# A mixed feed-forward kernel: the order of TensorE's products within a chunk, and of the first mix

## What was changed

In the steady chunk TensorE's order becomes: turn of the coefficients, lora half 0, down half 0 and up half 1 of chunk i-2, lora half 1, convolution of chunk i-1, down half 1, base. The turn of z moves from in front of base into it, behind its second step. ScalarE and VectorE follow: the second gelu half comes behind the first output copy, and the bias additions of z behind the second lora half. In the head, the mix of chunk 1 comes in front of the rest of chunk 0's base, its scores come after two steps of the last part of the base and not at its end, and VectorE adds the bias to chunk 1's y before it forms x1 of chunk 0's first half.

```diff
--- before.py
+++ after.py
@@ -444,17 +444,17 @@
                 scores_exp(i)
 
             def chunk(i, more=True):
-                if there(i - 2):
-                    gelu(i - 2, 1)
                 for g in range(NG):
                     keep_x(i, g)
                 h_high(i, 0)
                 if there(i - 2):
-                    for f in range(NF):
-                        out_tiles(i - 2, f)
+                    out_tiles(i - 2, 0)
+                    gelu(i - 2, 1)
+                h_high(i, 1)
+                if there(i - 2):
+                    out_tiles(i - 2, 1)
                 for n in range(2):
                     z_out(i - 1, n)
-                h_high(i, 1)
                 for g in range(NG):
                     x1_out(i - 1, g)
                 if more:
@@ -579,12 +579,12 @@
                 coef_turned(i)
                 h_full(i, 0)
                 h_low(i, 0)
-                z_bias(i - 1)
                 h_full(i, 1)
                 h_low(i, 1)
+                z_bias(i - 1)
                 sums(i, more)
 
-            def sums(i, more=True, last_bank=ps_b):
+            def sums(i, more=True):
                 x1_sum(i, 0)
                 if more:
                     for g in range(NG):
@@ -592,7 +592,7 @@
                     for g in range(NG):
                         y_low(i + 1, g)
                     scores_softmax(i + 1)
-                x1_sum(i, 1, last_bank)
+                x1_sum(i, 1)
 
             def last_tile(t):
 
@@ -654,7 +654,13 @@
                 h_full(0, n, ps_a[n])
                 h_low(0, n)
             ve.wait_ge(s_mb[1], 16)
-            sums(0, last_bank=ps_up[3])
+            for g in range(NG):
+                y_full(1, g)
+            x1_sum(0, 0)
+            for g in range(NG):
+                y_low(1, g)
+            scores_softmax(1)
+            x1_sum(0, 1, ps_up[3])
             chunk(1)
             with ve.Fori(2, NCH - 1) as i:
                 chunk(i)
@@ -840,17 +846,15 @@
 
             def chunk(i, more=True):
                 turn_coef(i)
-                if there(i - 2):
-                    up_fill(i - 2, 1)
                 lora_down(i, 0)
                 if there(i - 2):
                     down_fill(i - 2, 0)
+                    up_fill(i - 2, 1)
+                lora_down(i, 1)
                 conv(i - 1)
                 if there(i - 2):
                     down_fill(i - 2, 1)
-                lora_down(i, 1)
-                turn_z(i - 1)
-                base_up(i, 0, [(PH - 1, turn_x1, i - 1)])
+                base_up(i, 0, [(1, turn_z, i - 1), (PH - 1, turn_x1, i - 1)])
                 if more:
                     for g in range(NG):
                         mix(i + 1, g)
@@ -906,11 +910,11 @@
             turn_coef(0)
             lora_down(0, 1, ps_a[1])
             base_up(0, 1, steps=range(PH))
+            pe.wait_ge(s_mx[1], 16 * BG)
+            for g in range(NG):
+                mix(1, g)
             base_up(0, 0, steps=range(PH, 2 * PH))
-            pe.wait_ge(s_mx[1], 16 * BG)
-            for g in range(NG):
-                mix(1, g)
-            base_up(0, 1, [(2 * PH - 1, scores, 1)], range(PH, 2 * PH))
+            base_up(0, 1, [(PH + 1, scores, 1)], range(PH, 2 * PH))
             chunk(1)
             with pe.Fori(2, NCH - 1) as i:
                 chunk(i)
```

More of the change, by code:

```diff
@@ L908, in _ @@
             base_up(0, 1, steps=range(PH))
-            base_up(0, 0, steps=range(PH, 2 * PH))
             pe.wait_ge(s_mx[1], 16 * BG)
@@ L912, in _ @@
                 mix(1, g)
-            base_up(0, 1, [(2 * PH - 1, scores, 1)], range(PH, 2 * PH))
+            base_up(0, 0, steps=range(PH, 2 * PH))
+            base_up(0, 1, [(PH + 1, scores, 1)], range(PH, 2 * PH))
             chunk(1)
```

## The computation

```
# layer 0: a mix of the 32 channels with weights per batch, then a dense layer with low-rank experts
y     = einsum('boi,bih->boh', agg_w(cond), x) + agg_b(cond)      # "mix", 64 batches of 32 x 512
base  = einsum('bsi,oi->bso', y, W_org)
coef  = softmax(einsum('bk,ek->be', y.mean(1) @ Wq.T, lora_keys) / sqrt(128))
h     = einsum('bsi,eir->bser', y, lora_down)                     # 8 experts of rank 64
x1    = x + base + einsum('be,bser,ero->bso', coef, h, lora_up)
# layer 1: a grouped convolution (9 taps), a permutation, a gelu MLP for each of 16 heads
z     = conv1d(x1, weight, pad=4, groups=4) + ctx(cond) + fside
t     = z[..., perm] as 16 heads of 32
o     = gelu(t @ up) @ down, permuted back
out   = x1 + o
```

## Baseline

| what | before |
|---|---|
| median of 3 runs | 299.01 us (298.68 to 300.99) |
| the profiled execution's own time / its span | 301.83 us / 299.6 us |
| TensorE matmul busy | 257.1 us, 86% of the span |
| ScalarE busy / VectorE busy / GpSimd busy | 112.0 / 94.3 / 86.7 us |
| busy TensorE in 110 to 140 us, in 50 to 60 us | 28.26 of 30 us, 7.14 of 10 us |
| granted clock, mean; in 110 to 140 us; in 50 to 60 us | 0.942; 1.00; 0.83 |
| gather, median from issue to landing | 3.5 us |
| bias additions of a chunk's z (VectorE, two) | 1.29 us |
| chain that ended last: PE, ACT, DMA, issue | 71%, 8%, 7%, 6% |

### One profiled run, no edit

One profiled execution on the slowest core, in us unless ns is written; L12 is line 12 of the kernel. 1 busy time (PEld: TensorE's weight loads), 2 busy tenths in 40 slices (PEclk: granted clock), 3 DMA queues, 4 the chain that ended last, 5 costly groups with the idle time before them and its releaser, 6 DMA issues.

```text
span 299.6 us, 5112 instructions
## 1 busy us (share of the span) xinstructions
PE 257.1 (86%) x1875; PEld 186.6 (62%) x1875; DVE 94.3 (31%) x183; ACT 112.0 (37%) x203; POOL 86.7 (29%) x78
## 2 busy tenths in 40 slices
PE   2947998899799979998999889998999799968660
PEld 1327886688568846885678567866687667624220
DVE  1434448135313441334133512350316132001020
ACT  5421212122552275227522662265234823233230
POOL 4000000005012630354035404540426042630782
PEclk9977899799999999999999999997999999998875
DMA  6539701315034543354335533552437133723463
GB/s 209 215 108 223 192 0 35 107 71 164 22 98 97 155 68 106 67 170 79 103 47 186 85 92 48 185 95 50 90 113 165 37 36 112 161 52 93 146 70 35
DMA packets 31549, 31.36 MB, mean 105 GB/s; under 512 B 5290, under 2 KB 26666, under 8 KB 31154
## 3 DMA queue, kind: packets, MB, share of 16 engines
q1 hardware_dynamic: 25394, 22.82, 25.7%
q0 software_dynamic: 6144, 8.39, 18.2%
HBM read 14.15 MB, written 12.85 MB: 90 GB/s over the span
## 4 chain that ended last, share of the span: by engine, by line
PE 71%; ACT 8%; DMA 7%; issue 6%; DVE 2%; SPq 2%; POOL 1%; POOLq 1%; ACTq 0%
PE ps_b L742 9%; PE ps_b L743 8%; PE ps_b L744 8%; PE ps_up L764 6%; PE ps_up L720 6%; PE ps_a L742 6%; PE ps_a L743 5%; PE ps_a L744 5%; PE ps_dn L782 4%; PE ps_a L689 4%; ACT act L417 4%; DMA kern_tab<-kern 3%; ACT L417 3%; PE ps_up L729 2%; PE ps_up L737 2%
## 5 line engine op out<-in xcount | busy, mean ns | idle before, releaser
L305 POOL DMA_INDIRECT gat<-ztab,index x32 | 31.4, 980 | 119.1 <-DMA ztab<-z 71.4
L314 POOL DMA_INDIRECT out_t<-oT,isc x28 | 44.5, 1589 | 70.8 <-ACT oT L423 64.4
L742 PE MATMUL ps_a<-y_h,dw_h 128*128 128x256 f32 x128 | 38.5, 301 | 0.0
L744 PE MATMUL ps_a<-y_h,dw_l 128*128 128x256 f32 x128 | 36.7, 287 | 0.0
L743 PE MATMUL ps_a<-y_l,dw_h 128*128 128x256 f32 x128 | 36.6, 286 | 0.0
L417 ACT ACTIVATE act<-ps_up 128x512 f32<-128x512 f32 x56 | 28.9, 604 | 18.4 <-PE ps_up L764 18.4
L764 PE MATMUL ps_up<-gat,upf_s 32*128 32x256 f32 x242 | 21.3, 432 | 12.3 <-ACT act L417 10.3
L386 ACT CAST y_h<-yf 128x512 fp32r<-128x512 f32 x16 | 9.9, 619 | 54.7 <-DVE yf L513 40.8
L742 PEld LDWEIGHTS ps_a<-y_h,dw_h 128*128 128x128 f32 x128 | 25.0, 195 | 5.7 <-issue 5.6
L562 DVE TENSOR_TENSOR hf<-ps_a,coefT 128x512 f32<-128x512 f32 x16 | 11.1, 691 | 54.6 <-PE ps_a L744 54.5
L742 PE MATMUL ps_b<-Wt_h,y_h 128*128 128x512 f32 x60 | 25.7, 428 | 2.6 <-ACT y_h L386 1.8
(11 more groups left out here) (120 smaller groups left out, 372.1 us busy)
## 6 DMA issues: line engine op xcount, KB each, us to landing
xs<-in_x SPq DMA_DIRECT2D x16, 256.0 KB, 2.7
x1p<-x SPq DMA_DIRECT2D x64, 64.0 KB, 2.2
ztab<-z SPq DMA_DIRECT2D x8, 512.0 KB, 2.6
out_t<-x1T SPq DMA_DIRECT2D x16, 256.0 KB, 3.2
stage_w<-in_down SPq DMA_DIRECT2D x1, 1024.0 KB, 7.6
stage_w<-in_Wt SPq DMA_DIRECT2D x1, 1024.0 KB, 9.6
stage_w<-in_up SPq DMA_DIRECT2D x1, 1024.0 KB, 8.4
mix_bias<-kern_b_tab SPq DMA_DIRECT2D x1, 896.0 KB, 9.2
```

What stands on the lines that cost most here:

```text
L305: pool.indirect_dma_start(out=gat[:, t, :], out_offset=None, in_=ztab[odd], in_offset=bass.IndirectOffsetOnAxis(ap=ig[:, t:t + 1], axis=0) ...
L314: pool.indirect_dma_start(out=out.rearrange("l (c t) -> (l c) t", t=TN), out_offset=bass.IndirectOffsetOnAxis(ap=index[:, t:t + 1], axis=0 ...
L742: mm(dst, lh, rh, start=start, stop=False)
L744: return mm(dst, ll, rh, start=False, stop=stop)
```

## Timing with the edit

Change in run time: -4.7%.

The changed kernel took 286.24 us (285.69 to 286.99), against 300.0 us for the kernel before (298.68 to 302.86, now four runs). The ratio is 0.953, with a 95% interval of 0.945 to 0.961. The profiled executions have spans of 284.0 and 299.6 us.

What follows compares the result with a forecast made beforehand. From chunk 2 on TensorE was taken to set the time, about 30.4 us a chunk. 299.0 - 10.3 (gelu waits) - 2.8 (head) + 1.0 (gathers) = 286.9 us; predicted 286.8 us, range 283.5 to 291.5.

Steps and rivals of the forecast that it cites:

- The 10.3 us of gelu waits: Steady chunks: TensorE's six waits of 1.7 us before the second half of the up products all go, 10.3 us saved.
- The convolution would ask for the second gelu half just after its end: Steady chunk: the second gelu half ends at about 148.3, the convolution asks for it at about 149.1, so no new wait.
- The turn of z, two steps into base: Steady chunk: bias additions take 1.3 us after the convolution; the turn comes near 154.3, where it stood before.
- The gathers would have almost no slack: Steady chunk: second gather lands at 164.5, up products ask at about 164.8; 0.2 us a chunk charged, 1 us in all.
- The head would give 2.8 us: Head: most of the 1.5 us wait for coef_d and chunk 0's 1.4 us convolution wait for x1p go, 2.8 us together.
- The tail would shift whole: After chunk 7: the tail hangs on that chunk's end and moves with it; its own 2.9 us wait for x1p stays.
- an extra that the forecast had named without a size: Head: perhaps a little more than 2.8 us saved, because the clock sagged to 0.83 around the old gap; no size given.

## Afterwards

### Why the prediction was right

The main cause is the wait of TensorE for a gelu that ScalarE had not finished. Before the change the second half of the up products stood directly behind the previous chunk's end. At that point ScalarE had just done the exp of the scores and had to load another table (1.28 us) before the four gelus that empty the same PSUM banks, so TensorE stood idle 1.7 us in each of six chunks. These are ScalarE's end of the exp, its table load and the gelus in one of them, and TensorE's up products:

```profile
138.97 0.19 ACT L391 ACTIVATION_READ_ACCUMULATOR coef_e<-ps_dn,sc_st 8x1 f32 x1
139.18 1.28 ACT L417 ACT_TABLE_LOAD   x1
140.47 2.06 ACT L417 ACTIVATE act<-ps_up 128x512 f32<-128x512 f32 x4
...
142.67 1.15 PE L764 MATMUL ps_up<-gat,upf_s 32*128 32x256 f32 x16 [1.74 <-ACT act L417]
```

After the change 4 us of other products stand in between, and the chunk takes 28.72 us and not 30.36 us. With the new chunk order alone, and the old head, the kernel took 288.9 us, and the whole change took 286.2 us where the kernel before took 300.0 us.

Point by point:

- **The 10.3 us of gelu waits would all go.** Right. They are absent from the trace; 1.64 us a chunk over six chunks is 9.8 us. The Trainium skill, in "ScalarE activation tables: per-element evaluation and per-set limits", section "What a function is on this engine", says that functions of different sets are one table load of 1283 ns apart. The trace agrees: the load in front of the gelu took 1.28 us. Whether the wait could also have been shortened on ScalarE's side, with the gelu in front of the exp, was not tried.
- **The convolution would ask for the second gelu half just after its end, about 0.8 us later.** Right: 0.7 us. This distance carries the gain. With the convolution and down half 1 put back in front of lora half 1 it asked 3 us earlier, waited 2.3 us in each of six chunks, and the kernel took 302.9 us, the same as before within the interval (ratio 1.003, 0.995 to 1.011).
- **The turn of z, two steps into base, would find its data.** Right, with 0.9 us to spare. With the turn put in front of base TensorE waited 0.6 us a chunk and 1.4 us in chunk 1, and the kernel took 290.3 us.
- **The gathers would have almost no slack, charged 0.2 us a chunk, 1 us in all.** Mis-sized: no wait for them appeared in the chunks. The forecast took the median of 3.5 us from issue to landing in the old trace; in the new one the median is 2.9 us, and the second gather, issued at 152.66, was there by about 155.6 by that median, 1.1 us before the first of the up products. With those products put 2.1 us earlier TensorE waited 0.2 to 0.4 us for it in each steady chunk and the kernel took 291.3 us, so the slack is real and short of 2.1 us.
- **The head would give 2.8 us: 1.5 us of waiting for the coefficients and 1.4 us of the convolution waiting for the stored x1.** The size was right, 2.85 us between the same marks of both traces, but partly by cancellation. Both old waits went. A new wait of 0.8 us came that the forecast did not see: lora half 1 waits in chunk 1 for VectorE to empty the one bank that both halves use. Against it, lora half 0 of chunk 1, half of whose products had run at the lower clock behind the old wait, took 3.0 us and not 4.2, an extra that the forecast had named without a size. Putting the old head back under the new chunk order cost 2.7 us, and 2.8 us between the same marks, so the head's part is worth that.
- **The tail would shift whole.** Nearly: from the end of chunk 7's products the changed kernel needed 0.5 us more in its profiled execution (37.8 against 37.3 us). Nothing was run on it.

The sum of the forecast was 12.1 us off 299.0; measured were 13.8 us between medians. The missing part is the 1.0 us charged to the gathers, which did not come, and that the kernel before, measured again, is slower than its first three runs said (300.0 and not 299.0). Its idle stretches are sometimes followed by a lower clock. With the idle filled by throwaway products, everything else in place, its time fell by 0.6% (0.1 to 1.0%), about 1.7 us, in spite of 0.1 us of added length in each chunk; that this small gain comes from the clock fits the trace of the filled kernel, whose chunks all run at 1.00, but is not shown apart. That keeping TensorE busy is by itself the gain is excluded by the same run: TensorE was busy 30.00 us of 30, and the time was 299.5 us.

### What to carry to other kernels

When one engine is the limit and its waits come from a consumer that must empty a shared buffer, list for every entry of its order when the consumer ends and when the entry asks; put independent work of at least the missing time between them, and then check the next entry that uses the same buffer. Here, with the up products moved and the convolution left in its old place, the wait only moved on (2.3 us where 1.7 us had been, and no gain at all); with the turn of z left in its old place 4.1 of the 13.8 us were lost. The three entries belong together. Leave each such distance some slack in the trace, here 0.7 to 2.3 us, and read it again after the move.

### What the runs showed of the hardware

A short wait can be followed by a loss of about its own length again. This is the kernel before, in stretches of 2 us behind the gelu wait of one chunk, which ended at 203.36; the columns are the busy time of PE, its weight loads, VectorE, ScalarE and GpSimd, then the granted clock, the DMA share and GB/s:

```profile
200.00:202.00 2.00, 1.62 (x10) 0.96 (x9) 1.03 (x4) 1.99 (x3) 0.22 (x1) 1.00 0.17 26
202.00:204.00 2.00, 0.64 (x8) 0.60 (x12) 0.21 (x2) 1.22 (x3) 0.00 (x0) 0.88 0.14 33
204.00:206.00 2.00, 2.00 (x19) 1.30 (x12) 0.00 (x0) 0.50 (x2) 0.00 (x0) 0.50 0.40 98
206.00:208.00 2.00, 2.00 (x16) 2.00 (x16) 0.00 (x0) 2.00 (x6) 0.00 (x0) 0.77 0.00 0
208.00:210.00 2.00, 2.00 (x26) 1.30 (x24) 0.69 (x1) 0.74 (x3) 0.00 (x0) 1.00 0.34 81
```

TensorE had waited 1.74 us, then ran at 0.50 (1.2 GHz) and came back to 1.00 (2.4 GHz); this chunk took 31.94 us, 1.6 us over its neighbours, which had the same wait at full clock. In the profiles of the kernel before and of the one with the convolution back in front, whose chunks have waits of 1.7 and 2.3 us, 3 of 10 measured chunks are 1.4 to 1.7 us too long; in the five kernels whose chunks have no wait, a filled one, or at most 0.6 us, none of 25 is. The Trainium skill, in "TensorE: Matmul & The Clock Gate", section "HAM oscillation — how this bites in real kernels", describes waits that bring the clock down again and again. The trace agrees that it happens behind a wait, but here only in some chunks, with the same wait each time. What decides in which chunk was not settled. Nor was the wide scatter of the kernel before (299.2 to 306.9 us in 17 runs, the changed one 285.7 to 287.0 in only 4): the filled kernel still lay between 297.8 and 303.6 us in 12 runs, so these idle stretches are at most one source of it.
